# The first projection takes x·w1 tile by tile as x lands; the mean is removed at the eviction; norms on all partitions

**Profile.** How to read it: one execution, slowest core, us unless ns; L and a number is a source line. 1 busy time by engine, 2 the same in 40 slices (tenths; PEclk the granted TensorE clock), 3 DMA queues, 4 the chain that set the end, 5 groups by cost and what they waited for, 6 DMA issues and landing times.

```text
span 2596.2 us, 30091 instructions; the slowest of 8 cores (2582.5 to 2596.2 us)
## 1 busy us (share of the span) xinstructions
PE 2520.2 (97%) x11602; PEld 1132.7 (44%) x11602; DVE 989.0 (38%) x1521; ACT 390.3 (15%) x534; POOL 203.5 (8%) x373
## 2 busy tenths in 40 slices
PE   2899999999999999999999999999999999999998
PEld 0344444444444444444444444444444444444443
DVE  4435567533444556322235564211001001144444
ACT  3432323122222000000001110000000000000000
POOL 0000000011100011000000000000000000000000
PEclk9899999999999999999999999999999999999999
DMA  8679987896555555666668876644444444377773
GB/s 211 131 145 192 198 194 150 183 166 102 83 85 86 81 90 98 140 148 151 138 117 198 195 185 150 134 77 74 81 73 77 78 74 81 65 150 152 153 154 98
DMA packets 104876, 333.39 MB, mean 128 GB/s; under 512 B 11936, under 2 KB 28320, under 8 KB 104608
## 3 DMA queue, kind: packets, MB, share of 16 engines
q0 software_dynamic: 65424, 195.06, 46.1%
q1 hardware_dynamic: 35856, 123.82, 16.0%
q10 hardware_dynamic: 3456, 12.58, 1.8%
HBM read 492.87 MB, written 33.57 MB: 203 GB/s over the span
## 4 chain that ended last, share of the span: by engine, by line
PE 93%; DMA 3%; SPq 1%; DVE 1%; ACT 1%; issue 0%; POOL 0%; DVEq 0%; ACTq 0%; POOLq 0%
PE ps L455 23%; PE ps L432 23%; PE ps L399 22%; PE ps L366 9%; PE ps L343 8%; PE ps L298 4%; PE ps L463 2%; DMA arena<-xT 2%; SPq L1104 1%; PE ps L278 1%; DMA arena<-wst 1%; PE ps L309 1%; DVE arena L555 0%; ACT arena L966 0%; PE ps L312 0%
## 5 line engine op out<-in xcount | busy, mean ns | idle before, releaser
L432 PE MATMUL ps<-arena 128*128 128x512 bf16 x2816 | 623.8, 380 | 2.5 <-DMA arena<-wst 2.5
L399 PE MATMUL ps<-arena 128*128 128x512 bf16 x2816 | 622.1, 379 | 0.0
L455 PE MATMUL ps<-arena 128*128 128x512 bf16 x2816 | 618.2, 379 | 0.0
L811 DVE TENSOR_TENSOR arena<-arena,ps 128x512 bf16<-128x512 f32 x176 | 120.6, 687 | 829.6 <-PE ps L432 821.4
L432 PEld LDWEIGHTS ps<-arena 128*128 128x128 bf16 x2816 | 275.8, 98 | 335.7 <-issue 5.9
L399 PEld LDWEIGHTS ps<-arena 128*128 128x128 bf16 x2816 | 275.7, 98 | 332.1
L455 PEld LDWEIGHTS ps<-arena 128*128 128x128 bf16 x2816 | 275.5, 98 | 332.2
L1224 POOL DMA_DIRECT2D arena<-wst x336 | 179.2, 534 | 2244.8 <-PE ps L399 570.3
L1024 ACT ACTIVATE arena<-ps 128x512 f32<-128x512 f32 x176 | 105.0, 597 | 1110.6 <-PE ps L399 1110.6
L343 PE MATMUL ps<-arena 128*128 128x512 bf16 x1024 | 232.5, 385 | 15.4 <-ACT arena L933 15.4
L343 PEld LDWEIGHTS ps<-arena 128*128 128x128 bf16 x1024 | 100.8, 99 | 145.4 <-issue 28.6
(11 more groups left out here) (160 smaller groups left out, 1191.2 us busy)
## 6 DMA issues: line engine op xcount, KB each, us to landing
arena<-wst POOLq DMA_DIRECT2D x336, 512.0 KB, 5.6
arena<-xT SPq DMA_DIRECT2D x136, 512.0 KB, 6.7
hspill<-arena SPq DMA_DIRECT2D x32, 512.0 KB, 11.0
arena<-hspill SPq DMA_DIRECT2D x32, 512.0 KB, 5.2
out<-arena SPq DMA_DIRECT2D x32, 512.0 KB, 4.1
arena<-xNB POOLq DMA_DIRECT2D x16, 512.0 KB, 12.9
arena<-xT POOLq DMA_DIRECT2D x16, 512.0 KB, 12.3
rr_bc<-hspill ACTq DMA_DIRECT2D x16, 512.0 KB, 6.9
```

Of the source, the lines that this page charges most:

```text
L399: mm = E.matmul(ps[bank][:, :], wg[:, k * 128:(k + 1) * 128], h2_pl[k][:, q * 512:(q + 1) * 512], start=k == 0, stop=k == NK - 1)
L432: mm = E.matmul(ps[bank][:, :], wu[:, k * 128:(k + 1) * 128], h2_pl[k][:, q * 512:(q + 1) * 512], start=k == 0, stop=k == NK - 1)
L455: mm = E.matmul(ps[b0 + q][:, :], wd[:, i * 128:(i + 1) * 128], ff_pl[j][:, q * 512:(q + 1) * 512], start=j == 0, stop=j == FFC - 1)
L811: E.tensor_tensor(ff_pl[j][:, q * 512:(q + 1) * 512], t5[q], ps[2 * gu_pair(s, 2 * j + q) + 1][:, :], AL.mult).then_inc(ff_rdy, 1)
```

**Timings so far.**

- time, median of 3 runs: 2598.84 us (2595.22 to 3118.33)
- profiled execution: 2597.71 us
- its span on the slowest core (core 1): 2596.2 us
- spans of the 8 cores: 2582.5 to 2596.2 us
- granted TensorE clock, mean over the span, by core: 0.991 to 0.994
- TensorE matmul busy: 2520.2 us (97%)
- VectorE busy: 989.0 us (38%)
- ScalarE busy: 390.3 us (15%)

**Computes.**

```python
def _layernorm(x, axis=-1, eps=1e-5):
    m = jnp.mean(x, axis=axis, keepdims=True)
    v = jnp.var(x, axis=axis, keepdims=True)
    return (x - m) / jnp.sqrt(v + eps)
...
def rmsnorm(x, w):
    var = jnp.mean(jnp.square(x), axis=-1, keepdims=True)
    return x * jax.lax.rsqrt(var + EPS) * w
...
# _L0_ffn_ref, x = hidden_states = the layer-normed input
h1 = rmsnorm(x, norm1_w)
v = jnp.einsum('btd,de->bte', h1, wv) + bv
attn = jnp.einsum('bte,ed->btd', v, wo)
h = x + attn
h2 = rmsnorm(h, norm2_w)
mlp = jnp.einsum('btf,fd->btd', jax.nn.silu(h2 @ w_gate) * (h2 @ w_up), w_down)
processed = h + mlp
return jnp.where(routed[..., None], processed, x)
...
# x: (4, 4096, 2048); D = 2048, FF = 5632; _L0_attn_ref is a linear recurrence over time
xn = _layernorm(x, axis=-1)
s = _L0_attn_ref(xn, ...)
g = _silu(_L0_ffn_ref(xn, ...))
x = x + s * g
```

**Change tried.** For the first half of the tokens:

- h1 is now x times norm1_w in bf16, with the mean still in it. It is made as each tile of x lands, 11 tiles by ScalarE and 5 by VectorE, and TensorE multiplies each at once for the first four units (two weight tiles, four banks).
- TensorE makes the sums over features of norm1_w times wv (c_sum: 16 matmuls of two columns for each weight tile, one column for the rounded value and one for what the rounding left). The eviction adds the mean times the negative sum and then multiplies by the root factor: two VectorE operations where one stood.
- Variance, reciprocals and roots are worked out on all 128 partitions, 512 tokens at a time (norms_of_first, scale_of_first), without the trip through DRAM.
- The decay parameters, before worked out between the landing tiles, are worked out in the middle of the product with wv; weight tiles 2, 3 and 4 are loaded only after the x tiles 7, 11 and 15 have landed; the accumulation for the second half starts three weight tiles later; in the product with wo the last eight tiles of x have their mean taken off there.

```diff
@@ -63,7 +63,35 @@
 
 def unit_bank(u):
 
-    return u % 4 if u < 32 else (u - 32) % 6
+    if u < 7:
+        return [0, 1, 2, 3, 6, 4, 5][u]
+    return [0, 1, 2, 3, 6][(u - 7) % 5] if u < 32 else (u - 32) % 6
+
+
+def unit_ahead(u):
+
+    return max(w for w in range(u) if unit_bank(w) == unit_bank(u))
+
+
+
+DVE_CAST = [2, 5, 8, 11, 14]
+NCA = NK - len(DVE_CAST)
+
+
+def act_casts(k):
+
+    return k + 1 - dve_casts(k)
+
+
+def dve_casts(k):
+    return len([t for t in DVE_CAST if t <= k])
+
+
+def st_tiles(e):
+
+    if e < 3:
+        return []
+    return [e - 3] if e < 13 else [2 * e - 16, 2 * e - 15]
 
...
+    w1n = tm.ap().bitcast(BF16)[:, 112:112 + 2 * NK]
+    cpair, negc = tm[:, 24:26], tm[:, 0:NK]
...
+        def c_sum(e, wt):
+
+            for k in range(NK):
+                mm = E.matmul(ps[7][:, 2 * e:2 * e + 2], wt[:, k * 128:(k + 1) * 128], w1n[:, 2 * k:2 * k + 2],
+                              start=k == 0, stop=k == NK - 1)
+            mm.then_inc(c_mm, 1)
+
 
         E.wait_ge(ones_set, 1)
+        E.wait_ge(w1_set, 1)
+        first = [weights(w_p3(0, e)) for e in range(2)]
+        for e in range(2):
+            c_sum(e, first[e])
         for k in range(NK):
+            if k in DVE_CAST:
+                E.wait_ge(h1_dve, dve_casts(k))
+            else:
+                E.wait_ge(h1_rdy, act_casts(k))
+            for u in range(4):
+                mm = E.matmul(ps[unit_bank(u)][:, :], first[u // 2][:, k * 128:(k + 1) * 128],
+                              h1_pl[k][:, u % 2 * 512:(u % 2 + 1) * 512], start=k == 0, stop=k == NK - 1)
+                if k == NK - 1:
+                    mm.then_inc(p_mm, 1)
             square_sum(k, 4, k == 0, k == NK - 1)
+        E.wait_ge(c_rd, 2)
         x_sum(0)
 
         for s in range(NSUB):
 
-            for e in range(NK):
+            for e in range(2 if s == 0 else 0, NK):
                 wt = weights(w_p3(s, e))
+                if s == 0:
+                    if e == 2:
+                        E.wait_ge(m_rdy, 1)
+                    E.wait_ge(c_rd, e)
+                    c_sum(e, wt)
                 for q in range(2):
                     u = 64 * s + 2 * e + q
-                    if u >= 4:
-                        E.wait_ge(p_ev, u - 3 if s == 0 else u - 5)
+                    if u in (5, 6):
+                        E.wait_ge(var_rdy, u - 4)
+                    elif u >= 7:
+                        E.wait_ge(p_ev, unit_ahead(u) + 1)
                     for k in range(NK):
-                        if e == 0 and q == 0:
-                            E.wait_ge(h1_rdy, NK * s + k + 1)
+                        if s == 1 and e == 0 and q == 0:
+                            E.wait_ge(h1_rdy, NCA + k + 1)
                         mm = E.matmul(ps[unit_bank(u)][:, :], wt[:, k * 128:(k + 1) * 128],
                                       h1_pl[k][:, q * 512:(q + 1) * 512], start=k == 0, stop=k == NK - 1)
                     mm.then_inc(p_mm, 1)
-                if s == 0 and e >= 1:
-                    if e == 1:
-                        E.wait_ge(row_cp, 1)
-                    square_sum(NK + e - 1, 4, e == 1, False)
+                if s == 0 and e >= 4:
+                    for t in st_tiles(e - 1):
+                        if t == 0:
+                            E.wait_ge(p_ev, 7)
+                        square_sum(NK + t, 4, t == 0, False)
                 if s == 1 and e < 2:
                     square_sum(hsq_no(0, NK - 2 + e), 6, False, e == 1)
 
@@ -354,12 +425,10 @@
                 wt = weights(w_p4(s, d))
                 for q in range(2):
                     u = 64 * s + 32 + 2 * d + q
-                    if s == 0 and d == 0:
-                        E.wait_ge(p_ev, u - 3)
-                    elif s == 0 and d == 2:
-                        E.wait_ge(row_cp, 2)
+                    if s == 0 and d == 2:
+                        E.wait_ge(row_cp, 1)
                     else:
-                        E.wait_ge(p_ev, u - 5)
+                        E.wait_ge(p_ev, unit_ahead(u) + 1)
                     for e in range(NK):
                         if d == 0:
...
@@ -367,7 +436,9 @@
                                       v_pl[e][:, q * 512:(q + 1) * 512], start=e == 0, stop=e == NK - 1)
                     mm.then_inc(p_mm, 1)
                 if s == 0 and d == 0:
+                    square_sum(2 * NK - 2, 4, False, False)
                     square_sum(2 * NK - 1, 4, False, True)
+                    E.wait_ge(p_ev, 32)
                     x_sum(1)
                 if d >= 2:
...
+                E.tensor_tensor(rowQ[:, cs], m_bc[:, cs], m_bc[:, cs], AL.mult)
+                E.drain()
+                if q == 0:
+                    E.wait_ge(hsq_mm, NK)
+                E.scalar_tensor_tensor(r_bc[:, cs], ps[4 + q][:, :], INV_D, rowQ[:, cs],
+                                       AL.mult, AL.subtract).then_inc(var_rdy, 1)
+                E.drain()
+                E.tensor_scalar(rr1_bc[:, cs], r_bc[:, cs], 1.0 + 1e-6, 1e-11, AL.mult, AL.add)
+                E.drain()
+                E.reciprocal(rr1_bc[:, cs], rr1_bc[:, cs]).then_inc(rr_dve, 1)
+
+        def scale_of_first():
+
+            for q in range(2):
+                cs = slice(q * 512, (q + 1) * 512)
+                E.tensor_single_scalar(r_bc[:, cs], r_bc[:, cs], 1e-5, AL.add)
+            E.drain()
+            for q in range(2):
+                cs = slice(q * 512, (q + 1) * 512)
+                E.reciprocal(r_bc[:, cs], r_bc[:, cs]).then_inc(r_dve, 1)
+
+        def c_read(e):
+
+            E.wait_ge(c_mm, max(e + 1, 2))
+            E.tensor_copy(cpair, ps[7][:, 2 * e:2 * e + 2]).then_inc(c_rd, 1)
+            E.drain()
+            E.tensor_tensor(negc[:, e:e + 1], cpair[:, 0:1], cpair[:, 1:2], AL.add)
+            E.drain()
+
         M, Q = tm[:, 0:8], tm[:, 8:16]
         var, t0, rv = tm[:, 24:32], tm[:, 32:40], tm[:, 48:56]
         rc, rc2 = tm[:, 56:64], tm[:, 64:72]
 
-        def token_var(s):
-
-            E.wait_ge(tm_in, 32 * (s + 1))
+        def token_var():
+
+            E.wait_ge(tm_in, 32)
             E.tensor_tensor(t0, M, M, AL.mult)
             E.drain()
             E.scalar_tensor_tensor(var, Q, INV_D, t0, AL.mult, AL.subtract)
...
@@ -716,28 +817,33 @@
         E.memset(negones_bf[:, :], -1.0)
         E.drain().then_inc(ones_set, 1)
 
+        E.wait_ge(vp_in, 16)
+        E.tensor_single_scalar(w1n[:, 0:2 * NK:2], vp[:, 16:32], -1.0, AL.mult)
+        E.drain()
+        E.scalar_tensor_tensor(w1n[:, 1:2 * NK:2], vp[:, 16:32], -1.0, w1n[:, 0:2 * NK:2], AL.mult, AL.subtract)
+        E.drain().then_inc(w1_set, 1)
+
 
         for k in range(NK):
             E.wait_ge(x0_in[k], 16)
-            if k == 0:
-                continue
-            E.tensor_tensor(accS, x0[0] if k == 1 else accS, x0[k], AL.add)
-            E.drain()
-            if k % 2 == 1 and k < 9:
-                decay_part(k // 2)
+            if k in DVE_CAST:
+                E.tensor_single_scalar(h1_pl[k], x0[k], vp[:, 16 + k:17 + k], AL.mult).then_inc(h1_dve, 1)
+            if k >= 1:
+                E.tensor_tensor(accS, x0[0] if k == 1 else accS, x0[k], AL.add)
+                E.drain()
         E.sem_inc(acc_rdy, 1)
+        for e in range(2):
+            c_read(e)
         mean_of(0)
-        for k in range(NK):
-            h1_sub(0, k)
-            if k == 8:
-                token_var(0)
-        E.wait_ge(bc_in, 32)
+        norms_of_first()
 
         for s in range(NSUB):
             c0 = s * TS
             for e in range(NK):
                 if s == 1 and e == 0:
-                    E.wait_ge(bc_in, 64)
+                    E.wait_ge(bc_in, 32)
+                if s == 0 and e >= 2:
+                    c_read(e)
                 for q in range(2):
                     n = 32 * s + 2 * e + q
                     u = 64 * s + 2 * e + q
@@ -745,15 +851,29 @@
                     E.wait_ge(p_mm, u + 1)
                     if n >= 2:
                         E.wait_ge(v_rdy, n - 1)
-                    E.tensor_tensor(t5[q], ps[unit_bank(u)][:, :], rr1_bc[:, cc:cc + 512],
-                                    AL.mult).then_inc(p_ev, 1)
+                    if s == 0:
+
+                        E.scalar_tensor_tensor(t5[q], m_bc[:, cc:cc + 512], negc[:, e:e + 1],
+                                               ps[unit_bank(u)][:, :], AL.mult, AL.add)
+                        E.drain()
+                        if e == 0:
+                            E.wait_ge(rr_rdy, q + 1)
+                        E.tensor_tensor(t5[q], t5[q], rr1_bc[:, cc:cc + 512], AL.mult).then_inc(p_ev, 1)
+                    else:
+                        E.tensor_tensor(t5[q], ps[unit_bank(u)][:, :], rr1_bc[:, cc:cc + 512],
+                                        AL.mult).then_inc(p_ev, 1)
                 if s == 0:
-                    E.wait_ge(xl_in[e % 6], 16 * (e // 6 + 1))
-                    if e == 0:
```

(159 more changed lines are left out.)

**Estimate beforehand.** The prediction took the head to be bound by landing and preparing x, with TensorE full from there on. A gain of 31 us less 11 given back made 20, so 2579 us, 8 in 10 between 2566 and 2593.

**After the run.** Run time went down by 0.64%.

The changed kernel takes 2581.51 us (median of 5 runs, from 2578.09), against 2598.84 before; the ratio is 0.9936, with a 95% interval from 0.9916 to 0.9955. The gain is about 0.64%, 17 us, small but clear of its interval. (Each kernel also had executions that were longer by up to some hundred microseconds, in which the cores of one die ran at a lower clock; they aren't compared.) The 2579 of the prediction was 2.5 us low.

A forecast was written before the change was run, and what follows sets the result against it.

The forecast's parts named there:

- head: Before TensorE is full: last x tile lands at 46 us, six units done near 70 instead of 101, gaining 31 us.
- given back: Behind the head: 13 more c_sums about 6 us, reciprocals at weight tile 4 3 to 4, moved squares 1; 11 together.
- TensorE stops at weight tile 3: After units 4 and 5, tile 3's sum waits for a VectorE read behind norms (11 us) and four evictions (6 us).
- the longer evictions and the extra subtractions fit: On VectorE, both fit into the 7 us that a weight tile takes.
- The way to a slower kernel: VectorE falls behind, 2.5 us at each of 13 tiles, and landing is no earlier: about 2619 us.

**Why the prediction had the mechanism right, and which steps it mis-sized.**

The forecast was 2579 us, a gain of 20, made of 31 us won in the head and 11 given back behind it; measured were 2581.5 us and a gain of 17 (ratio 0.9936, 0.9916 to 0.9955). Its chances put 0.95 on a change within 2%, and 0.64% is that; but such a band leaves open whether there is any gain, and there is one, clear of its interval. The step that failed is the sum of what is given back, below: two of its terms were put at nothing, and the three that it had were too large.

**The main cause.** The kernel is faster because h1 no longer waits for the mean. In the kernel before, ScalarE could cast a tile of x only after the last tile was in, the mean was known and VectorE had subtracted it: the last tile was in at 54.5 us, the first cast began at 62.3 and the product with wv ran freely at 83.5. With the mean taken off at the eviction, the last cast ends at 51.3 us, a microsecond after the last tile is in. Putting the subtraction back ahead of the casts, in a kernel that already cast after the landing, moved the start of the product with wo from 185.9 to 201.9 us (median of the cores), by 16.0 us, later than the 197.9 of the kernel before the change; the changed kernel starts it at 180.1. That kernel too has its norms on all partitions and no trip through DRAM, so the trip isn't what the gain comes from. The other parts cost less when taken back: ScalarE's 11 casts moved behind the landing 3.1 us, the order of the weight loads 3.8 us, the four units multiplied tile by tile as x lands 2.7 us. Added up these are 25.6 us, and the change nets 17.8; the difference goes into its sums, norms and waits.

**The step "head": right in the difference, 3 us off at both ends.** The prediction had six units done at 70 us where they had been done at 101, 31 us ahead. The trace has 72.9 against 104.1, 31.2 us ahead. It sized the landing of the last tile at 46 us; by its last cast it was 50.15 on the slowest core, and between 46.2 and 49.3 on the other seven; the term was too short by 4 us on that core. It had put the holding back of weight tiles at about 8 us (54.4 to 46); without that order the product with wo started 3.8 us later. And it counted the units before at 3.5 us each from 83.8, though the 49 matmuls from 83.53 took 13.42 us (0.27 us each, where 0.22 is usual): TensorE was then still at a lower granted clock (0.56 on the mean from 81 to 90 us). Both ends came 3 us later than forecast, from causes that have nothing to do with each other; that they cancel is luck.

**The step "TensorE stops at weight tile 3": right.** 9.07 us of idle time before the sum of tile 3, ended by VectorE's read of the sum of tile 2, which had been placed behind two reciprocals of 3.35 us and four evictions. With that one read moved ahead, the product with wo started 5.0 us earlier; with the two reciprocals left out 6.7 us earlier. So the norms on all partitions, which replaced a trip through DRAM, are a cost on the path: before, the first eviction did wait for the trip until 86.5 us, but TensorE was by then not waiting for an eviction. What the trip would cost beside the earlier units isn't shown: no run keeps it.

**The step "given back": the one that failed, 11 us forecast and 12.7 measured.** The 13 sums took 0.41 us each, 5.3 in all (forecast 6). The reciprocals at weight tile 4 cost a wait of 2.32 us (forecast 3 to 4). The squares, forecast at 1, cost nothing: both kernels make those of 14 tiles in this stretch. What the forecast put at nothing: the matmuls behind the idle stretches ran slower, 8.55 and 8.75 us for 32 where 7.07 is usual, together 3.2 us; and a third wait of 1.67 us at tile 12, where the third of the four steps of the decay parameters holds VectorE up (it waits 2.3 us for ScalarE, then runs 4 us of short operations). These four make 12.5 of the 12.7 us. The terms that the forecast had came to 7.6 us instead of 11, those that it lacked to 4.9; that the sum is only 1.7 off is luck again. A kernel that leaves out the sums from tile 2 on and uses those of tiles 0 and 1 in their place started the product with wo 20.0 us earlier and took 2558.5 us: what the sums and their reads cost, the wait of 9 us at tile 3 among it, is more than the 17.8 that the change nets.

**The step "the longer evictions and the extra subtractions fit": right.** From 190 us on the two kernels run the same phases in the same time; the last matmuls start at 2568.6 against 2587.4 us.

**The way to a slower kernel** (VectorE behind at every tile, 2.5 us at each of 13) didn't come about: three of the reads held TensorE up, by 9.1, 2.3 and 1.7 us, and at the other tiles VectorE was there in time.

**What to carry to other kernels.**

When the input's landing and preparation bind a kernel's head, ask first which operand has to wait for a statistic of the whole input, and move that statistic behind the product; here the wait for the mean, put back, cost 16.0 us, while keeping TensorE fed during the landing, which looks like the point of the change, was worth 3, because another engine held the next tiles anyway. Price what the move adds by its place in the other engine's order: a read of 0.15 us held TensorE up for 9 us, since it stood behind two reciprocals and four evictions and the next sum waited for it; moving that read alone gave 5.0 us back. A bank shared by small results of many tiles, each waiting for the read of the one before, ties TensorE to the slowest moment of the engine that reads it; no run here gives the sums more than one bank.

**What the runs showed of the hardware.**

- Matmuls of one or two columns follow each other at 25 ns. The 16 of a sum start at 56.38 us and the next product at 56.78, so 25 ns each, though each lasts 163 ns and has a weight load of its own, 128 columns in 96 ns; the 64 one-column matmuls before started within 1.6 us, also 25 ns each. The Trainium skill, "TensorE: Matmul & The Clock Gate", section "Wait — 56ns, not 53.3ns?", says that the distance between starts doesn't fall below about 25 ns however few columns there are; these traces agree.

```profile
L371 PEld LDWEIGHTS ps<-tm,arena x256: 95/96/108, 19.0 to 173.7; 128*128 128x128 bf16 x128
L371 PE MATMUL ps<-tm,arena x256: 163/163/168, 19.1 to 173.7; 128*128 128x2 bf16 x128
```

- An idle stretch can cost more than its own length. In the 9.07 us of waiting the granted clock, 1.00 until 64 us, fell from the upper of its two levels (2.4 GHz) to the lower (1.2 GHz), and behind them it came back: a mean of 0.62 over the idle part, 0.67 over the first matmuls, 1.00 from 78 us:

```profile
64.50:71.50 7.00, 0.00 (x0) 0.62 1.01 205
73.30:78.00 4.70, 4.70 (x22) 0.67 0.29 90
78.00:82.00 4.00, 4.00 (x30) 1.00 0.00 0
```

  (a stretch, its length, TensorE's busy time and matmuls, the granted clock, the share of the DMA engines and GB/s). The 32 matmuls behind took 8.55 us instead of 7.07. Behind the wait of 2.32 us, over which the clock was still 1.00, they took 8.75 (clock 0.65 over the first 4.9 us), and behind the one of 1.67 us 7.07 on this core, but 8.75 on core 4 of the same execution. In the kernel without the two reciprocals a wait of 2.36 us was followed by 7.07 us on four cores and by 8.39 to 8.75 on the other four. The same page of the Trainium skill, section "HAM oscillation — how this bites in real kernels", says that an idle gap brings the clock down and the next burst then starts slow; the long wait agrees. A wait of about 2 us can thus cost nothing more or another 1.7 us, in the same kernel, by the core; no run here settles what decides.
- A reciprocal of 512 float values on each of 128 partitions took 3.35 us on VectorE, five times the 0.69 us of a multiplication of the same size.
